# Two attention layers: the second layer's key projection folded into its query projection, batches taken in pairs

## The chip, the core and the metric

One core of a Trainium2 chip runs the whole program. The metric is the device time of one execution in microseconds. The engines are PE (TensorE, matmuls, with PEld its weight loads), ACT (ScalarE), DVE (VectorE), POOL (GpSimd) and SP (SyncE, which issues all transfers here).

## What is computed

`x` is 8 batches of 512 channels by 1024 positions (32 x 32). Two attention layers follow each other; both are y = x + out(attention(groupnorm(x))). The first has 8 heads of 64 channels, the second one head of 512, with biases on all projections. Of the reference for the second layer:

```python
h = _group_norm(x, gn_scale, gn_bias)          # 32 groups
q = _conv1x1(h, wq, bq); k = _conv1x1(h, wk, bk); v = _conv1x1(h, wv, bv)
attn = jnp.einsum('bci,bcj->bij', q, k) * c ** (-0.5)
attn = jax.nn.softmax(attn, axis=2)
out = jnp.einsum('bcj,bij->bci', v, attn)
return x + _conv1x1(out, wp, bp)
```

## The kernel before

The program has three stages with a barrier between them, one function each. Every engine's program is written out by hand, and engines meet through semaphores. Matmul operands are split into a high and a low part of float32r (`_hi`, `_lo`), and each product is three matmuls (`three`: high x high, high x low, low x high).

`split_weights` splits the first layer's weights in four groups (ACT `hi(g)`, DVE `lo(g)`, SP stores to DRAM), normalises the first batch, and multiplies the second layer's value and output weights in plain float32 (`prod`, L246), so that value and output projection are one matrix `w_m`. `bias` (L251) holds the folded bias.

`attend_heads` is the first layer. The change leaves its code alone.

`attend_single` is the second layer. It loads and splits `w_k`, `w_q` and `w_m`, and then goes over the batches: batch 0, a hardware loop over batches 1 to 6, batch 7 (`over_batches`). A batch is four units (U) of 256 queries. In PE's order for a batch stand: `project_q(0)`, `project_v(0)`, `project_v(1)`; then for each unit s the scores of its two tiles of 128 queries by 1024 keys, between them the turns (transposes, `turn_item`) of the probabilities of unit s - 1, then `project_q(s + 1)`, and `mixes(s - 1)`, which multiplies the turned probabilities with the values. At the end of the batch PE runs the turns of the last unit, with `project_k` of the *next* batch's four key tiles between them, and then `mixes(3)`.

Projections and scores go through `slot`, two PSUM buffers of 128 x 1024 used in turn. `order` lists the items that use it ("Q", "V", "S", "K", and "GN", group statistics), and `Slots` works out what each item waits for: `wait_free` waits until the item two places before has been read. ACT reads an item first (high part, or the exponential), DVE after it (low part, or the row maximum). `turn` and `mix` are PSUM pairs of their own. `n_hi`, `n_lo` hold the normalised input of one batch; the next batch's is written into them late in a batch (`next_norm`), when only the keys still have to be made from it. `finish(u)` (DVE, L1330) adds bias and residual to the four mixed tiles of a unit.

Of the kernel before, what the change touches and what calls it, by code (L numbers as in the profile page):

```python
# [5 lines left out]
ALU = mybir.AluOpType  # L23
# [5 lines left out]
P = 128  # L29
# [18 lines left out]
CHUNKS = W_Q1  # L48

# [20 lines left out]
class Slots:  # L70
# [22 lines left out]
    def slot(self, it):  # L93
        return self.pos[it] % 2
# [17 lines left out]
    def wait_free(self, eng, act_released, dve_released, b, it):  # L112

        n = self.pos[it] - 2
        if n < 0 and isinstance(b, int) and b == 0:
            kind = self.pre[n][0]
# [21 lines left out]
def split_weights(nc, x, w_in, v_in, t_in, scratch, w_m_dram, vecs, tables, b2, norm, n_hi, n_lo):  # L138


    with ExitStack() as ctx:
# [11 lines left out]
        w_m = sb("w_m_raw", [P, KT, C])  # L153
# [9 lines left out]
        prod_done, bias_done, b2_done = sem("w_prod_done"), sem("w_bias_done"), sem("w_b2")  # L163
        prod_copied, prod_stored = sem("w_prod_copied"), sem("w_prod_stored")
# [4 lines left out]
        def _(sp):  # L169
# [14 lines left out]
            sp.dma_start(wp[:], w_in[:, W_P1:W_P1 + KT, :]).then_inc(pair_in, 16)  # L184
            for g in range(GROUPS_OF_4):
                store(g)
                if g + 2 < GROUPS_OF_4:
                    load(g + 2)
            sp.wait_ge(prod_copied, 1)
            sp.dma_start(w_m_dram, w_m[:]).then_inc(prod_stored, 16)  # L190
            for k in range(2):
                sp.wait_ge(stored[k], 16 * (GROUPS_OF_4 // 2))
            sp.wait_ge(prod_stored, 16)

        @block.scalar
        def _(act):
# [13 lines left out]
            nc.scalar.activation(w_m[:], prod[:, :, :], ACT.Copy).then_inc(prod_copied, 1)  # L210

        @block.vector
        def _(dve):
# [17 lines left out]
            for g in range(2, GROUPS_OF_4):  # L231
                lo(g)
            dve.wait_ge(bias_done, 1)
            nc.vector.tensor_tensor(b2[:], bias[:, 0:KT], vecs[:, V_BP, :], ALU.add).then_inc(b2_done, 1)
# [3 lines left out]
        def _(pe):  # L238
# [10 lines left out]
            for ot in range(KT):  # L249
                for mt in range(KT):  # L250
                    last = nc.tensor.matmul(bias[:, ot:ot + 1], wp[:, mt, ot * P:(ot + 1) * P],  # L251
                                            vecs[:, V_BV, mt:mt + 1], start=(mt == 0), stop=(mt == KT - 1))
            last.then_inc(bias_done, 1)
# [672 lines left out]
def attend_single(nc, x1, out, w_in, w_m_dram, vecs, b2, ident, norm, n_hi, n_lo):  # L926


    with ExitStack() as ctx:
# [6 lines left out]
        w_q = sb("w_q", [P, KT, 2, HALF], F32R)  # L936
        w_k = sb("w_k", [P, KT, 2, HALF], F32R)
        w_m = sb("w_m", [P, KT, 2, HALF], F32R)
        k_hi = sb("k1_hi", [P, KT, N], F32R)
        k_lo = sb("k1_lo", [P, KT, N], F32R)  # L940
# [8 lines left out]
        y = sb("y", [P, 2, KT, QU])  # L949
        neg_raw = sb("neg_raw", [P, PROBS])  # L950
        neg_max = sb("neg_max1", [P, PROBS])
# [7 lines left out]
        w_loaded = [sem(f"w1_loaded{i}") for i in range(3 * KT)]  # L959
# [7 lines left out]
        scale_passed = sem("scale1_passed")  # L967
        raw_ready = sem("raw_ready")
        max_ready = sem("max1_ready")
# [8 lines left out]
        MEANS_AT, VARS_AT = 1, 2  # L978

        def order(last):  # L980
            items = [("Q", 0), ("V", 0), ("V", 1)]
# [17 lines left out]
        chunks = [(w, kt) for w in (w_k, w_q, w_m) for kt in range(KT)]  # L999
        STAGED = PROBS * N // HALF  # L1000

        def staged(i):

            i %= STAGED
# [5 lines left out]
        def _(sp):  # L1010
# [3 lines left out]
            for i, (w, kt) in enumerate(chunks):  # L1014
                if i >= STAGED:
                    sp.wait_ge(w_lo, i - STAGED + 1)
                source = w_m_dram[:, kt] if w is w_m else w_in[:, (W_K1 if w is w_k else W_Q1) + kt, :]
                sp.dma_start(staged(i), source).then_inc(w_loaded[i], 16)

            def body(b, last):  # L1020
# [34 lines left out]
            over_batches(sp, body)  # L1055
# [4 lines left out]
        def _(pe):  # L1060
            def project_k(r, b, m, n):

                at = m % 2 if n is b else r.slot(("K", m))
                if n is b:
                    if m >= 2:
                        pe.wait_ge(act_released, m - 1)
                        pe.wait_ge(dve_released, m - 1)
                else:
                    r.wait_free(pe, act_released, dve_released, b, ("K", m))
                ms = slice(m * P, (m + 1) * P)  # L1070
                for kt in range(KT):
                    if m == 0:
                        pe.wait_ge(norm.lo_done, n * KT + (B * KT + kt + 1))
                    if m == 0 and n is b:
                        pe.wait_ge(w_lo, kt + 1)
                    for half in range(2):
                        cols = slice(half * HALF, (half + 1) * HALF)
                        mm = three(nc, slot[:, at, cols], w_k[:, kt, 0, ms], w_k[:, kt, 1, ms],
                                   n_hi[:, kt, cols], n_lo[:, kt, cols], kt == 0, kt == KT - 1)
                mm.then_inc(slot_full, 1)  # L1080

            for m in range(KT):
                project_k(ring, 0, m, 0)

            def body(b, last):
                r = ring_last if last else ring

                def project_v(i):

                    r.wait_free(pe, act_released, dve_released, b, ("V", i))  # L1090
                    for jj in range(2):
                        js = slice((2 * i + jj) * P, (2 * i + jj + 1) * P)
                        for kt in range(KT):
                            mm = three(nc, slot[:, r.slot(("V", i)), jj * HALF:(jj + 1) * HALF],
                                       n_hi[:, kt, js], n_lo[:, kt, js], w_m[:, kt, 0, :], w_m[:, kt, 1, :],
# [3 lines left out]
                def project_q(u):  # L1099

                    r.wait_free(pe, act_released, dve_released, b, ("Q", u))
                    cols = slice(u * QU, (u + 1) * QU)
                    for m in range(KT):
                        for kt in range(KT):
                            ms = slice(m * P, (m + 1) * P)
                            mm = three(nc, slot[:, r.slot(("Q", u)), m * QU:(m + 1) * QU],
                                       w_q[:, kt, 0, ms], w_q[:, kt, 1, ms],
                                       n_hi[:, kt, cols], n_lo[:, kt, cols], kt == 0, kt == KT - 1)
                    mm.then_inc(slot_full, 1)

                def scores(u, t, half):
                    if half == 0:
                        r.wait_free(pe, act_released, dve_released, b, ("S", u, t))
                    if t == 0 and half == 0:
# [39 lines left out]
                if isinstance(b, int) and b == 0:  # L1154
                    pe.wait_ge(w_lo, 2 * KT)
                project_q(0)
                if isinstance(b, int) and b == 0:
                    pe.wait_ge(w_lo, 3 * KT)
                project_v(0)
                project_v(1)  # L1160
                for s in range(U):
# [4 lines left out]
                    if s + 1 < U:  # L1166
                        project_q(s + 1)
# [7 lines left out]
                    if s >= 1:  # L1175
                        mixes(s - 1)
# [301 lines left out]
```

## Time and profile before

| what | us |
|---|---|
| timed runs, median of 3 (lowest, highest) | 3824.71 (3823.82, 3825.13) |
| span of the profiled execution, first to last instruction | 3817.1 |
| PE busy | 3618.0 (95% of the span) |
| DVE, ACT, POOL busy | 2178.6, 2055.4, 993.5 |
| mean granted clock of PE | 0.994 |
| second layer's first load issued at | 2472.04 |

The span is inside the time of an execution; the timed runs are 7.6 us (median) longer than the span of the profiled one. The mean busy shares mix three stages, so each stage is read from its own stretch.

### The profile page before, as it was taken

The numbers are of one execution on the slowest core, as the hardware profiler recorded it, in microseconds if no ns is written. First come the engines' busy times: TensorE is split into PE (matmuls) and PEld (weight loads), VectorE is DVE, ScalarE is ACT, GpSimd is POOL, SyncE is SP. The second block draws the span as 40 slices with busy tenths as digits, with TensorE's granted clock in tenths as the row PEclk, the third lists the DMA queues.
The fourth block names the chain that finished last, engine by engine and source line by source line (L and its number), as shares of the span: only waits on it lengthen the run. The fifth ranks groups of instructions, "written<-read, shape, count | busy, mean of one in ns | idle before, by whom it ended". The sixth has DMA issues, their size and how long they took to land. (4 is left out here: it accounts for less than half of the span.)

```text
span 3817.1 us, 66476 instructions
## 1 busy us (share of the span) xinstructions
PE 3618.0 (95%) x23168; PEld 3165.5 (83%) x23168; DVE 2178.6 (57%) x3698; ACT 2055.4 (54%) x3954; POOL 993.5 (26%) x820
## 2 busy tenths in 40 slices
PE   6998999999999999999999899899999999999999
PEld 4887887888788788788788788789889898888988
DVE  4885785686587488488488578533333333333422
ACT  3885786687588488488488578522222121221211
POOL 2333333234144134134233333301011010101100
PEclk8999999999999999999999999999999999999999
DMA  5102112111211211301210210211111111112101
GB/s 238 51 29 100 46 34 90 50 34 55 86 34 40 101 34 34 112 29 34 90 51 29 100 45 29 83 51 54 46 67 45 56 39 52 56 43 67 45 23 34
DMA packets 83239, 222.82 MB, mean 58 GB/s; under 512 B 6608, under 2 KB 39504, under 8 KB 81488
## 3 DMA queue, kind: packets, MB, share of 16 engines
q1 hardware_dynamic: 82896, 218.28, 17.1%
q8 instruction: 211, 3.46, 0.4%
q14 instruction: 132, 1.08, 0.1%
HBM read 175.26 MB, written 42.99 MB: 57 GB/s over the span
## 5 line engine op out<-in xcount | busy, mean ns | idle before, releaser
L889 POOL TENSOR_SCALAR probs<-probs,inverse 128x1024 f32<-128x1024 f32 x512 | 575.7, 1125 | 1273.1 <-DVE inverse L818 1270.9
L717 ACT ACTIVATE probs<-slot,neg_max 128x1024 f32<-128x1024 f32 x512 | 570.7, 1115 | 448.0 <-DVE neg_max L812 443.5
L822 DVE TENSOR_TENSOR pt_lo<-turn,pt_hi 128x512 fp32r<-128x512 f32 x1024 | 691.4, 685 | 92.0 <-ACT pt_hi L723 89.0
L607 PE MATMUL turn<-tables,probs 128*128 128x128 f32 x4096 | 630.4, 276 | 40.2 <-DVE pt_lo L822 39.5
L812 DVE TENSOR_REDUCE neg_max<-slot 128x1 f32<-128x1024 f32 x512 | 622.8, 1216 | 27.1 <-PE slot L596 18.0
L607 PEld LDWEIGHTS turn<-tables,probs 128*128 128x128 f32 x4096 | 470.4, 140 | 162.6 <-DVE pt_lo L822 78.3
L723 ACT ACTIVATE pt_hi<-turn 128x512 fp32r<-128x512 f32 x1024 | 589.8, 592 | 27.8 <-PE turn L607 18.3
L622 PE MATMUL mix<-pt_hi,vt 128*128 128x256 f32 x2048 | 492.2, 321 | 0.2 <-DVE pt_lo L822 0.2
L595 PE MATMUL slot<-k_hi,q_st 128*128 128x512 f32 x1024 | 428.9, 419 | 56.7 <-ACT probs L717 25.1
L622 PE MATMUL mix<-pt_lo,vt 128*128 128x256 f32 x2048 | 409.0, 281 | 0.0
L596 PE MATMUL slot<-k_lo,q_st 128*128 128x512 f32 x1024 | 404.3, 395 | 0.0
L362 PE MATMUL slot<-n_hi,w_qk 128*128 128x256 f32 x1024 | 301.5, 294 | 55.9 <-ACT probs L717 23.9
L1394 POOL TENSOR_SCALAR probs<-probs,inverse 128x1024 f32<-128x1024 f32 x64 | 71.8, 1122 | 1076.1 <-DVE inverse L1317 1076.1
L622 PEld LDWEIGHTS mix<-pt_lo,vt 128*128 128x128 f32 x2048 | 315.0, 189 | 0.0
L622 PEld LDWEIGHTS mix<-pt_hi,vt 128*128 128x128 f32 x2048 | 309.3, 191 | 0.4 <-DVE pt_lo L822 0.4
L362 PE MATMUL mix<-pt_hi,v_hi 128*128 128x256 f32 x1024 | 291.7, 285 | 4.5 <-DVE y L1330 3.1
L595 PEld LDWEIGHTS slot<-k_hi,q_st 128*128 128x128 f32 x1024 | 192.6, 188 | 120.5 <-ACT probs L717 60.4
L364 PE MATMUL mix<-pt_hi,v_lo 128*128 128x256 f32 x1024 | 289.7, 283 | 0.0
L363 PE MATMUL mix<-pt_lo,v_hi 128*128 128x256 f32 x1024 | 289.7, 283 | 0.0
L364 PE MATMUL slot<-n_hi,w_qk 128*128 128x256 f32 x1024 | 289.3, 283 | 0.0
L363 PE MATMUL slot<-n_lo,w_qk 128*128 128x256 f32 x1024 | 288.7, 282 | 0.0
L1230 ACT ACTIVATE pt_hi<-turn 128x512 fp32r<-128x512 f32 x128 | 76.2, 597 | 333.3 <-PE turn L1132 333.3
(121 smaller groups left out, 7251.4 us busy)
## 6 DMA issues: line engine op xcount, KB each, us to landing
x_in<-x SPq DMA_DIRECT2D x120, 512.0 KB, 3.6
w_qk<-w_split_dram SPq DMA_DIRECT2D x64, 512.0 KB, 3.6
w_vo<-w_split_dram SPq DMA_DIRECT2D x64, 512.0 KB, 4.9
probs<-x SPq DMA_DIRECT2D x32, 512.0 KB, 4.2
x<-probs SPq DMA_DIRECT2D x32, 512.0 KB, 5.6
y<-x SPq DMA_DIRECT2D x32, 512.0 KB, 3.8
out<-y SPq DMA_DIRECT2D x32, 512.0 KB, 2.9
w_split_dram<-w_split SPq DMA_DIRECT2D x4, 2048.0 KB, 8.9
```

The lines of the kernel that those rows point to most:

```text
L362: nc.tensor.matmul(out, w_hi, m_hi, start=first, stop=False)
L363: nc.tensor.matmul(out, w_hi, m_lo, start=False, stop=False)
L364: return nc.tensor.matmul(out, w_lo, m_hi, start=False, stop=last)
L595: nc.tensor.matmul(out, q_st[:, h % 2, at:at + P], k_hi[:, h % 2, cols], start=True, stop=False)
L596: mm = nc.tensor.matmul(out, q_st[:, h % 2, at:at + P], k_lo[:, h % 2, cols], start=False, stop=True)
L607: mm = nc.tensor.transpose(turn[:, a % 2, jj, t * P:(t + 1) * P], probs[:, (TILES * u + t) % TILES_KEPT, (2 * a + jj) * P:(2 * a + jj + 1) ...
L622: mm = nc.tensor.matmul(mix[:, u % 2, 0:QU], vt[:, 2 * a + jj, u // UNITS, :], part[:, a, jj, :], start=(n == 0 and a + jj == 0), stop=(n ...
L717: nc.scalar.activation(probs[:, k, :], slot[:, r.slot(("S", u, t)), :], ACT.Exp, bias=neg_max[:, k:k + 1], accum_out=total[:, k:k + 1]).th ...
L723: nc.scalar.activation(pt_hi[:, a], turn[:, a % 2], ACT.Copy).then_inc(turn_hi, 1)
L812: nc.vector.tensor_reduce(neg_max[:, k:k + 1], slot[:, r.slot(("S", u, t)), :], AX_X, ALU.max, negate=True).then_inc(max_ready, 1)
L822: nc.vector.tensor_tensor(pt_lo[:, a], turn[:, a % 2], f(pt_hi[:, a]), ALU.subtract).then_inc(turn_lo, 1)
L889: nc.gpsimd.tensor_scalar(probs[:, k, :], probs[:, k, :], inverse[:, k:k + 1], 1.0, ALU.mult, ALU.mult).then_inc(probs_ready, 1)
```

## The change

With wq h + bq and wk h' + bk, a score is h^T (wq^T wk) h' + (wk^T bq)·h' + (wq^T bk)·h + bq·bk. The two last terms depend on the query alone. The changed kernel computes G = wq^T wk once, projects queries with G (bias wk^T bq), and takes scores with the normalised input `n` itself. The terms that depend on the query alone are the same along a row and cancel in the softmax; they are still computed, subtracted from the negated row maximum and added again.

- `split_weights`: loads wq and wk too, transposes both on PE (32 transposes into `prod`, each set copied out by ACT), multiplies them (16 float32 calls), makes two more vectors by one-column products (32 calls), and stores `w_m` and G.
- `attend_single`: no keys, no `w_k`, `w_q`; `w_g` in their place. The normalised input has two buffer pairs, `n_his` and `n_los`, used by odd and even batches, so the loop (`over_pairs`) is over pairs of batches: batch 0, three passes over two batches, batch 7.
- The early query projection ("Q", U): unit 0 of the next batch is projected between the turns at the end of a batch, in four parts.
- `dot_part` (DVE): eight passes over 128 x 1024 sum weight times `n` over the eight pieces that a partition holds; they stand in `finish` of the last unit, two behind each addition (`next_dots`). For batch 0 they run at the layer's start.
- `key_bias_dots` (PE, items "KB"): 2 x 4 products with a column of ones, which sum `dot` over the partitions, between `project_v(0)` and `project_v(1)`; DVE copies them out.
- `maxima` (DVE): two one-column operations where one stood.

The core of the diff (parts that only rename or pass on names are left out):

```diff
         def order(last):
-            items = [("Q", 0), ("V", 0), ("V", 1)]
+            items = [("V", 0), ("KB", 0), ("KB", 1), ("V", 1)]
...
-            return items if last else items + [("K", m) for m in range(KT)]
-
-        pre = [("K", m) for m in range(KT)]
-        ring = Slots(pre, order(False), ("K", "V", "Q", "S"), ("K", "V", "Q", "GN"))
+            return items if last else items + [("Q", U)]
+
+        pre = [("Q", U)]
+        ring = Slots(pre, order(False), ("V", "Q", "S"), ("V", "Q", "GN", "KB"))
...
+                def key_bias_dots(k):
+
+                    r.wait_free(pe, act_released, dve_released, b, ("KB", k))
+                    pe.wait_ge(dot_step, b * DOTS + DOTS)
+                    for t in range(4):
+                        qs = slice((4 * k + t) * P, (4 * k + t + 1) * P)
+                        mm = nc.tensor.matmul(slot[:, r.slot(("KB", k)), t:t + 1], dot[:, qs], turned[:, T_ONES, 0:1],
+                                              start=True, stop=True)
                     mm.then_inc(slot_full, 1)
...
                         mm = three(nc, slot[:, r.slot(("S", u, t)), cols], q_hi[:, kt, qs], q_lo[:, kt, qs],
-                                   k_hi[:, kt, cols], k_lo[:, kt, cols], kt == 0, kt == KT - 1)
+                                   n_his[par][:, kt, cols], n_los[par][:, kt, cols], kt == 0, kt == KT - 1)
...
                 project_v(0)
+                key_bias_dots(0)
+                key_bias_dots(1)
                 project_v(1)
...
+                if not last:
+                    r.wait_free(pe, act_released, dve_released, b, ("Q", U))
+                    pe.wait_ge(norm.lo_done, b * KT + (B * KT + 2 * KT))
                 for a in range(TURNS):
                     turn_item(U - 1, a)
                     if not last:
-                        project_k(r, b, a, b + 1)
+                        mm = project_q(U, r.slot(("Q", U)), 1 - par, [a])
+                        if a == KT - 1:
+                            mm.then_inc(slot_full, 1)
                 mixes(U - 1)
...
+            def dot_part(n, par, i):
+
+
+                part = f((n_his if i < KT else n_los)[par][:, i % KT])
+                weight = turned[:, T_QBK, i % KT:i % KT + 1]
+                if i == 0:
+                    step = nc.vector.tensor_scalar(dot[:], part, weight, turned[:, T_BOTH, 0:1], ALU.mult, ALU.add)
+                else:
+                    dve.wait_ge(dot_step, n * DOTS + i)
+                    step = nc.vector.scalar_tensor_tensor(dot[:], part, weight, dot[:], ALU.mult, ALU.add)
+                step.then_inc(dot_step, 1)
```

Three places in the order of the built programs. First PE in `split_weights`, before (`w_v`, `w_p` are the second layer's value and output weights):

```order
0 L237 UNCONDITIONAL_BRANCH [waits barrier_Pool_Activation_PE_DVE_SP_release]
1 L307 MATMUL first_group<-norm_mean_var,tables 128x4 [waits norm_tiles,small_in]
2 L323 MATMUL first_group<-norm_var,tables 128x4 [waits norm_chain]
3 L246 MATMUL w_prod<-w_p,w_v 128x512 [waits w_pair_in]
4 L246 MATMUL w_prod<-w_p,w_v 128x512 x15
5 L251 MATMUL w_bias<-vecs,w_p 128x1 x16
6 L141 UNCONDITIONAL_BRANCH
```

And after, the same place of PE:

```order
3 L255 MATMUL w_prod<-w_p,w_v 128x512 [waits w_pair_in]
4 L255 MATMUL w_prod<-w_p,w_v 128x512 x15
5 L262 MATMUL w_bias<-vecs,w_p 128x1 x16
6 L275 MATMUL w_prod<-tables,w_q 128x128 [waits w_prod_copied,w_qk_in]
7 L275 MATMUL w_prod<-tables,w_q 128x128 x15
8 L275 MATMUL w_prod<-tables,w_k 128x128 [waits w_rows_copied]
9 L275 MATMUL w_prod<-tables,w_k 128x128 x15
10 L282 MATMUL w_prod<-w_k_rows,w_q_rows 128x512 [waits w_rows_copied]
```

All of it reuses the four banks of `w_prod`, so every piece waits for ACT's copy of the piece before; behind the last row stand 15 more calls and the 32 one-column calls, and then the barrier.

Second, PE at the start of a batch in the loop of the second layer, between the last product of `project_v(0)` and the first of `project_v(1)`, before:

```order
6097 L363 MATMUL slot<-w_m,n_hi 128x512
6098 L364 MATMUL slot<-w_m,n_lo 128x512
6099 L60 REGISTER_ALU
6100 L60 REGISTER_ALU [waits act1_released]
6101 L362 MATMUL slot<-w_m,n_hi 128x512 [waits dve1_released]
6102 L363 MATMUL slot<-w_m,n_hi 128x512
```

And after (the product with `key_bias_dot` is KB 0 first, then KB 1):

```order
5763 L397 MATMUL slot<-w_m,n_lo 128x512
5764 L46 REGISTER_ALU
5765 L46 ISA [waits act1_released]
5766 L1136 ISA [waits dve1_released]
5767 L1139 MATMUL slot<-turned_vecs,key_bias_dot 128x1 [waits dot_step]
5768 L1139 MATMUL slot<-turned_vecs,key_bias_dot 128x1 x3
5769 L46 REGISTER_ALU
5770 L46 REGISTER_ALU [waits act1_released]
5771 L1139 MATMUL slot<-turned_vecs,key_bias_dot 128x1 [waits dot_step,dve1_released]
5772 L1139 MATMUL slot<-turned_vecs,key_bias_dot 128x1 x3
5773 L46 REGISTER_ALU
5774 L395 MATMUL slot<-w_m,n_hi 128x512 [waits dve1_released]
```

Before, the waits in row 6100 and 6101 are for readers of the query projection, one item further back. Now the waits in rows 5770 and 5771 are for the readers of V 0, the item that PE ended just before.

Third, DVE at the end of a batch, before (in the loop):

```order
1645 L1321 TENSOR_TENSOR pt_lo<-turn,pt_hi 128x512 [waits turn1_hi]
1646 L1276 REGISTER_ALU
1647 L1277 SCALAR_TENSOR_TENSOR k_lo<-slot,vecs,k_hi 128x1024 [waits act1_released]
...
1657 L1321 TENSOR_TENSOR pt_lo<-turn,pt_hi 128x512 [waits turn1_hi]
1658 L1276 REGISTER_ALU
1659 L1277 SCALAR_TENSOR_TENSOR k_lo<-slot,vecs,k_hi 128x1024 [waits act1_released]
1660 L1330 SCALAR_TENSOR_TENSOR y<-mix,b,y 128x256 [waits mix1_full,y_loaded1]
1661 L1330 SCALAR_TENSOR_TENSOR y<-mix,b,y 128x256 [waits mix1_full] x3
```

And after (of batch 0, which has no register rows between):

```order
1499 L1371 TENSOR_TENSOR pt_lo<-turn,pt_hi 128x512 [waits turn1_hi] x4
1500 L1307 SCALAR_TENSOR_TENSOR q_lo<-slot,turned_vecs,q_hi 128x256 [waits act1_released]
1501 L1307 SCALAR_TENSOR_TENSOR q_lo<-slot,turned_vecs,q_hi 128x256 x3
1502 L1380 SCALAR_TENSOR_TENSOR y<-mix,b,y 128x256 [waits mix1_full,y_loaded1,norm_lo_done]
1503 L1318 TENSOR_SCALAR key_bias_dot<-n_hi,turned_vecs 128x1024
1504 L1321 SCALAR_TENSOR_TENSOR key_bias_dot<-n_hi,turned_vecs,key_bias_dot 128x1024 [waits dot_step]
1505 L1380 SCALAR_TENSOR_TENSOR y<-mix,b,y 128x256 [waits mix1_full]
1506 L1321 SCALAR_TENSOR_TENSOR key_bias_dot<-n_hi,turned_vecs,key_bias_dot 128x1024 [waits dot_step] x2
1507 L1380 SCALAR_TENSOR_TENSOR y<-mix,b,y 128x256 [waits mix1_full]
1508 L1321 SCALAR_TENSOR_TENSOR key_bias_dot<-n_lo,turned_vecs,key_bias_dot 128x1024 [waits dot_step] x2
1509 L1380 SCALAR_TENSOR_TENSOR y<-mix,b,y 128x256 [waits mix1_full]
1510 L1321 SCALAR_TENSOR_TENSOR key_bias_dot<-n_lo,turned_vecs,key_bias_dot 128x1024 [waits dot_step] x2
```

The four key passes are gone; the query's low part and eight passes on the dot buffer are new there, the latter between the additions that free the mix buffers.

## Rows read from the trace of the kernel before

**Rows 1.** The page's first part: busy us (share of span), instructions.

```profile
span 3817.1 us, 66476 instructions
...
PE 3618.0 (95%) x23168; PEld 3165.5 (83%) x23168; DVE 2178.6 (57%) x3698; ACT 2055.4 (54%) x3954; POOL 993.5 (26%) x820
```

**Rows 2.** PE's waits, 2440 to 3817 us: total, times, longest.

```profile
PE slot L362 <- issue: 8.0, 7, 1.7
```

**Rows 3.** Windows, PE, a batch's tail: stretch, length, busy (records), clock, DMA.

```profile
2962.70:2986.90 24.20, 24.20 (x115) 1.00 0.06 22
```

**Rows 4.** The chain that ended last, last batch's turns: start, us, what.

```profile
3796.94 0.45 PE turn L1132 x4
3797.41 0.60 ACT pt_hi L1230
3798.04 0.70 DVE pt_lo L1321
3798.79 0.67 PE turn L1132 x4
```

**Rows 5.** Timeline at the end of a V tile: start, us, engine.

```profile
2849.60 0.39 PE L362 MATMUL slot<-k_hi,q_hi 128*128 128x512 f32 x1
2849.80 1.03 ACT L1209 ACTIVATE v_hi<-slot 128x1024 fp32r<-128x1024 f32 x1 [4.58 <-PE slot L364]
...
2850.86 1.23 DVE L1291 TENSOR_TENSOR v_lo<-slot,v_hi 128x1024 fp32r<-128x1024 f32 x1 [4.38 <-ACT v_hi L1209]
```

**Rows 6.** Timeline of the weight preparation, 19 to 54 us.

```profile
19.07 17.04 PE L246 MATMUL w_prod<-w_p,w_v 128*128 128x512 f32 x32 [0.97 <-DMA w_p<-w_in]
...
32.52 3.60 PE L246 MATMUL w_prod<-w_p,w_v 128*128 128x512 f32 x8
...
33.73 1.91 ACT L201 ACTIVATE w_split<-w_raw 128x2048 fp32r<-128x2048 f32 x1 [5.28 <-DMA w_raw<-w_in]
...
35.95 4.15 PE L251 MATMUL w_bias<-vecs,w_p 128*128 128x1 f32 x32
36.15 1.88 ACT L210 ACTIVATE w_m_raw<-w_prod 128x2048 f32<-128x2048 f32 x1 [0.51 <-PE w_prod L246]
39.77 0.52 SPq L190 DMA_DIRECT2D w_m_dram<-w_m_raw  x1
...
49.18 0.80 SPq L477 DMA_DIRECT2D w_qk<-w_split_dram  x2
```

**Rows 7.** VectorE's groups by form, second layer: busy us, mean ns, idle before.

```profile
L1330 DVE SCALAR_TENSOR_TENSOR y<-mix,b,y 128x256 f32<-128x256 f32 x128 | 61.3, 483 | 203.0 <-PE mix L364 202.8
...
L1277 DVE SCALAR_TENSOR_TENSOR k_lo<-slot,vecs,k_hi 128x1024 fp32r<-128x1024 f32 x32 | 41.1, 1284 | 138.2 <-ACT k_hi L1195 138.2
```

**Rows 8.** Timeline of the second layer's start, VectorE and ScalarE.

```profile
2479.70 2.71 DVE L1272 TENSOR_TENSOR w_q<-probs,w_q 128x512 fp32r<-128x512 f32 x4
...
2507.63 1.66 DVE L1299 SCALAR_TENSOR_TENSOR q_lo<-slot,vecs,q_hi 128x256 fp32r<-128x256 f32 x4 [4.77 <-ACT q_hi L1215]
...
2517.23 1.03 ACT L1209 ACTIVATE v_hi<-slot 128x1024 fp32r<-128x1024 f32 x1 [4.58 <-PE slot L364]
```

**Rows 9.** Windows, PE: stretch, length, busy (records), clock, DMA share, GB/s.

```profile
2476.30:2479.30 3.00, 2.94 (x7) 0.50 0.96 313
...
53.30:59.30 6.00, 5.94 (x28) 0.50 0.92 373
...
38.90:39.40 0.50, 0.50 (x5) 0.50 1.23 524
3797.00:3802.00 5.00, 2.61 (x20) 1.00 0.30 105
```

**Rows 10.** Windows, all engines, early in the weight preparation: last two DMA share, GB/s.

```profile
20.00:25.00 5.00, 5.00 (x7) 2.02 (x6) 2.31 (x6) 2.99 (x3) 2.13 (x2) 1.00 0.98 415
25.00:30.00 5.00, 5.00 (x13) 2.16 (x12) 5.00 (x3) 3.45 (x3) 4.37 (x2) 1.00 1.03 441
```

**Rows 11.** Timeline, VectorE, beside GpSimd's part of the norm.

```profile
2950.78 2.64 DVE L352 TENSOR_SCALAR x_in<-x_in,norm_a,norm_b 128x1024 f32<-128x1024 f32 x1 [0.40 <-ACT n_hi L346]
```

More of the change, by code:

```diff
@@ L923, in _, with over_pairs, attend_single @@
             over_batches(pool, body)
-def attend_single(nc, x1, out, w_in, w_m_dram, vecs, b2, ident, norm, n_hi, n_lo):
+def over_pairs(eng, body):
+    body(0, 0, False)
+    with eng.Fori(0, (B - 2) // 2, 1) as i:
+        body(i * 2 + 1, 1, False)
+        body(i * 2 + 2, 0, False)
+    body(B - 1, 1, True)
+def attend_single(nc, x1, out, pairs_dram, b2, turned, ident, norm, n_hi, n_lo):
     with ExitStack() as ctx:
@@ L1012, in load_x, with body @@
                 sp.dma_start(x_in[:, i % 2], x1[b, i * P:(i + 1) * P, :]).then_inc(x_loaded[i % 2], 16)
[L1014 to L1020, printed above, removed]
+            for i, (w, which, kt) in enumerate(chunks):
+                sp.dma_start(staged(i), pairs_dram[:, which, kt]).then_inc(w_loaded[i], 16)
+            def body(b, par, last):
                 def residual(u):
@@ L1060, in _, with project_q, body @@
         def _(pe):
[L1061 to L1085, printed above, removed]
+            def project_q(u, at, par, ms=range(KT)):
+                cols = slice((u % U) * QU, (u % U + 1) * QU)
+                for m in ms:
+                    for kt in range(KT):
+                        rows = slice(m * P, (m + 1) * P)
+                        mm = three(nc, slot[:, at, m * QU:(m + 1) * QU], w_g[:, kt, 0, rows], w_g[:, kt, 1, rows],
+                                   n_his[par][:, kt, cols], n_los[par][:, kt, cols], kt == 0, kt == KT - 1)
+                return mm
+            pe.wait_ge(norm.lo_done, B * KT + KT)
+            pe.wait_ge(w_lo, KT)
+            project_q(U, 0, 0).then_inc(slot_full, 1)
+            pe.wait_ge(w_lo, 2 * KT)
+            def body(b, par, last):
                 r = ring_last if last else ring
@@ L1187, in split_hi, with q_his, body @@
             def split_hi(i):
[L1188 removed]
+                w, which, kt = chunks[i]
                 act.wait_ge(w_loaded[i], 16)
                 nc.scalar.activation(w[:, kt, 0, :], staged(i), ACT.Copy).then_inc(w_hi, 1)
[L1192 to L1196 removed]
+            def q_his(at):
+                for m in range(KT):
+                    done = nc.scalar.activation(q_hi[:, m], slot[:, at, m * QU:(m + 1) * QU], ACT.Identity,
+                                                bias=turned[:, T_KBQ, m:m + 1])
+                done.then_inc(act_released, 1)
             for i in range(2 * KT):
                 split_hi(i)
[L1200 to L1204 removed]
+            act.wait_ge(slot_full, 1)
+            q_his(0)
+            def body(b, par, last):
                 r = ring_last if last else ring
@@ L1261, in body @@
                     turn_his(U - 1, a)
-                    if not last:
-                        k_his(r, b, a, b + 1)
-            over_batches(act, body)
+                if not last:
+                    act.wait_ge(slot_full, r.full(b, ("Q", U)))
+                    q_his(r.slot(("Q", U)))
+            over_pairs(act, body)
         @block.vector
@@ L1380, in body @@
                     turn_los(U - 1, a)
-                    if not last:
-                        k_los(r, b, a, b + 1)
-                finish(U - 1)
-            over_batches(dve, body)
+                if not last:
+                    dve.wait_ge(act_released, r.act_done(b, ("Q", U)))
+                    q_los(r.slot(("Q", U)))
+                    dve.wait_ge(norm.lo_done, b * KT + (B * KT + 2 * KT))
+                finish(U - 1, None if last else next_dots)
+            over_pairs(dve, body)
         @block.gpsimd
         def _(pool):
-            def body(b, last):
+            def body(b, par, last):
                 r = ring_last if last else ring
```

206 lines of the change are left out of this document (122 added, 84 removed).

## Prediction

> **What bounds the kernel now.** I read the page first. PE is busy for 95% of the span of 3817.1 us [rows 1], so the question for every edit is whether it takes time out of PE's own row or only out of an engine that PE does not wait for. Then I listed PE's waits from 2440 us on, which is the second layer: the largest kind inside the loop is "issue", 8.0 us in all, against some 1,340 us of layer [rows 2]. So this layer is a queue of matmuls that runs without holes, and its length is the sum of them. The two places where that is not so are the weight preparation ahead of the first layer and the start of the second layer; both are changed, and I read them from timelines.
>
> **What is removed.** The key projection is 96 matmuls of 512 columns for each batch. At a batch boundary they stand between the four turns of the last unit; that stretch lasts 24.20 us with PE busy throughout [rows 3]. Four turns of 0.45 us [rows 4] are in it and stay, so the keys cost 24.20 - 4 x 0.45 = **22.4 us** a batch, 5.60 us for each of the four tiles of 24 matmuls (0.233 us a matmul of 512 columns, half that for 256). Scores read the normalised input in place of the keys: same shapes, same count. The query projection has the same count too: 48 matmuls of 256 columns for a unit, with the folded matrix; only the one for unit 0 moves to the boundary before.
>
> **What the move uncovers.** Between the turns now stand 12 matmuls of 256 columns, 12 x 0.117 = 1.40 us, where 5.60 us stood. What they have to cover is the way of a turned tile through ScalarE and VectorE: from PE's end at 3797.39 to PE's next start at 3798.79 is 1.40 us in the last batch, where nothing covers it [rows 4]. So cover and need are equal; I add nothing, and the mixes start at most some tenths later. For seven boundaries: 7 x 22.4 = 156.8 us less.
>
> **What is added in each batch.** The new items KB 0 and KB 1 share the ring of two slots. KB 0 takes the slot of the early query projection and is free to go; KB 1 takes the slot of V 0, and the order of the changed PE shows its wait for both readers of V 0, which has only just ended. Behind it on PE stands V 1, and behind that everything. The row of such a release: a V tile ended at 2849.60 (the next tile's first matmul), its VectorE read ended at 2850.86 + 1.23 = 2852.09, that is 2.49 us later [rows 5]. KB 0 runs inside that wait. KB 1 itself is four float32 products with one column. The nearest row is the bias product: 32 records, two for each call, in 4.15 us [rows 6], so 0.26 us a call and 1.04 us for four. V 1 then starts 2.49 + 1.04 = **3.53 us** after V 0's end, where it followed at once before. Bounds: 2.5 us if KB 1 were free, 4.1 us if its products take twice as long as the row.
>
> The eight passes of VectorE that make the dot product stand among the four additions of the last unit. A two-tensor pass over 128x1024 took 1.284 us with one operand in PSUM and an addition 0.483 us [rows 7]; I take 1.28 for each pass. VectorE begins the first addition some 3.45 us after the mixes start, since the query's low part comes first (ScalarE's part, which I take to last about as long, 1.8 us with its hand-over, then VectorE's 1.66 us [rows 8]); four groups of 0.48 + 2 x 1.28 = 3.05 us end at 15.6 us. PE wants the dots after its mixes (4 x 2.8 us) and V 0 (5.6 us), at 16.8 us. They are hidden by **1.2 us**, and an addition is never late for the buffer that a mix waits for (the first ends at 3.9 us, the third mix starts at 5.6 us). The two extra one-column operations in each row maximum delay the exponential, but there PE has the next 5.6 us tile to do: nothing.
>
> So a boundary changes by -22.4 + 3.5 = -18.87 us, seven times **-132.1 us**.
>
> **The loop.** A loop of six passes over one batch jumps back five times; with two batches in a body there are three passes and two jumps. PE's waits for issue at layer 2's body starts sum to 8.0 us, the longest 1.7 [rows 2]. Three fifths of it go: **-4.8 us** (bounds 0 and -8).
>
> **Start of the second layer.** Before, V 1 of batch 0 starts at 2517.23 - 0.2 - 5.60 = 2511.4 us (its ScalarE read starts 0.2 us after its end [rows 5, 8]). After, PE can start when the four parts of the folded weight are split, when VectorE now begins the next weight, 2479.70 [rows 8]. The array is at 0.50 there: after an idle stretch it stayed at 0.50 for 3.0 us from 2476.3, and for 6.0 us from 53.3 after a longer one [rows 9]. With the first, the query projection takes 5.6 + 1.5 = 7.1 us, V 0 ends at 2492.4. VectorE's chain is longer: splits until 2482.41 [rows 8], dots 8 x 1.28 until 2492.7, the query's low part until 2494.3, V 0's until 2495.6. Then KB 1, and V 1 starts at 2496.7: **-14.7 us**, batch 0's key-bias wait included (bounds -14.0 and -15.5).
>
> **The weight preparation.** This is the price. It is a stage of its own between barriers: the first layer's loads start at 49.18 [rows 6], and nothing of the first layer overlaps it. Two loads of 1 MB more stand ahead of the last pieces of the first layer's weights; at the 441 GB/s that the queues moved [rows 10], or the 415 of its neighbours, they cost about 5 us. ScalarE's last split, which waits for such a load and starts at 33.73 [rows 6], moves to 38.8, ends at 40.7, and the copy of the first product behind it ends at 42.6. Only then may PE use the four banks again. From there a chain in which each link waits for the one before: 16 transposes (0.45/4 us each at full clock [rows 4]; the clock had fallen to 0.50 at 38.9 [rows 9], so 3.6 us), a copy (0.51 + 1.88 us [rows 6]), 16 transposes, a copy, the product of 16 calls (17.04 us, as the product that is there [rows 6]), and then 32 one-column calls. Those: the same calls ran 2.95 us at full clock and 1.2 us at half, which makes 0.111 us a record at full; 64 records with the same 2.95 us of grace take 11.2 us. 42.6 + 2 x (3.6 + 2.39) + 17.04 + 11.2 = 82.8, and with the additions behind it 84. The store of the folded matrix ends about as late: product end 71.6, copy 2.39, and 9.4 us from a store's issue to the next stage [rows 6], 83.4. **+34.8 us.** Bounds: transposes at 1.8 us, the product at 8 records in 3.60 us [rows 6] (14.4), the columns at 7.1 and a quick store give +24; all at half clock (28.8 and 14.2) gives +49.
>
> **Sum.** -132.1 - 4.8 - 14.7 + 34.8 = -116.8 us. The profiled execution's span is 3817.1; the timed runs lie at 3823.8 to 3825.1, a constant 7.6 us more, so 3824.7 - 116.8 = **3707.9 us**, 3.1% less. All unknowns at one end give 3690 and 3732. A measurement of this kernel tells 0.2% (7.6 us) from no change.
>
> **Rivals.**
>
> *The key-bias gap costs the clock.* Around each KB wait PE has 3.5 us with nothing but one-column products. The bias product, which is such work, lost the clock 2.95 us after the big product ended [rows 6, 9]. If each gap drops it for the 3.0 to 6.0 us seen above, 1.5 to 3.0 us are lost eight times: 3720 to 3732. Against it: in the last batch, from 3797 to 3802, PE was busy for 2.61 of 5.00 us in bursts and stayed at 1.00 [rows 9]. The Trainium skill, "TensorE: Matmul & The Clock Gate", Part 1, says that the half rate is the array's default state and that activity releases it; by that rule a gap filled with one-column products is at risk, and the time would be this rival's. 15%.
>
> *The dots are late.* One single-tensor pass over 128x1024 took 2.64 us in the stretch where GpSimd works on the same kind of data [rows 11]. If the dots took that, the four groups last 23.0 us and end at 26.5, 9.7 us after PE wants them, seven times: 3776. Against it: GpSimd has no work at a boundary; its part of the norm is due before the tail. 6%.
>
> *Slower.* The gain that is left is 116.8 us, 14.6 us for each of the eight gaps. A stretch at half clock loses half its length, so the kernel is slower if the clock stays at 0.50 for more than 29 us behind each gap: 3825 and more. For it: that the gap comes back in every batch. Against it: it came back after 3.0 and 6.0 us of work at the two places where it was down [rows 9]. 3%.
>
> *The fold gains nothing* would need PE to be covered by something else in this layer; its waits leave no room for that [rows 2]. 1%.
>
> **Chances.** My forecast, with 3690 to 3732 as its own ends, 75%. I give 3692 to 3732 as range: it holds nearly all of the forecast and the clock rival. Faster by more than 0.2%: the forecast, the first two rivals, 96%; within 0.2%: 1%; slower: 3%.
>
> **What would show it.** No row writes keys; VectorE shows eight passes on the dot buffer in each batch, near 1.28 us and ended before KB 0. PE's wait ahead of KB 1 is about 1.5 to 2.5 us with VectorE as its releaser, eight times, and the granted clock stays at 1.00 behind it. A batch of the layer gets shorter by some 19 us. The first layer's first load is issued near 84 us, not 49. PE's waits for issue in the second layer come at two body starts. I am wrong if the preparation runs on past 95 us, if the clock falls in the gaps, or if the dots make KB 0 wait.

## The result, and the profile after

| | before | after |
|---|---|---|
| median, us (lowest to highest; 4 runs each) | 3824.27 (3822.59 to 3825.13) | 3743.77 (3720.29 to 3745.09) |
| span of the profiled execution, us | 3817.1 | 3743.0 |

The ratio is 0.9776 (95% interval 0.9758 to 0.9794): faster by 2.2%. The forecast was 3708, with a range of 3692 to 3732; the time lies 12 us above its upper end. The prediction was wrong in size, by 36 us.

The first part of the page after, which answers to [rows 1]: PE has 512 matmuls fewer, and its busy time fell by 97.5 us, yet the span by 74.1 only.

```profile
span 3743.0 us, 65284 instructions
...
PE 3520.5 (94%) x22656; PEld 3088.2 (83%) x22656; DVE 2233.3 (60%) x3810; ACT 2027.5 (54%) x3921; POOL 993.7 (27%) x820
```

To see which stage fell short, I cut both spans at SP's first load of each layer. SP's queue after:

```profile
79.30 0.80 SPq L510 DMA_DIRECT2D w_qk<-w_split_dram  x2
...
2505.46 2.70 SPq L1061 DMA_DIRECT2D probs<-w_pairs_dram  x6
```

Before, these loads were issued at 49.18 [rows 6] and, from the same view of the trace before, at

```profile
2472.04 2.24 SPq L1018 DMA_DIRECT2D probs<-w_in  x5
```

V 1 of batch 0 ends 0.2 us ahead of its ScalarE read. That read started at 2517.23 before [rows 8]; after:

```profile
2538.28 1.03 ACT L1246 ACTIVATE v_hi<-slot 128x1024 fp32r<-128x1024 f32 x1 [10.14 <-PE slot L397]
```

| part of the span | forecast, us | measured, us |
|---|---|---|
| weight preparation | +34.8 | 79.30 - 49.18 = +30.1 |
| first layer | 0 | 2426.2 - 2422.9 = +3.3 |
| second layer up to V 1 of batch 0 | -14.7 | 32.6 - 45.0 = -12.4 |
| rest of the second layer | -136.9 | 1204.9 - 1300.0 = -95.1 |
| sum | -116.8 | -74.1 |

The miss is 42.7 us of span, and 41.8 of it lie in the rest of the second layer. PE's waits from 2470 us on, which answer to [rows 2] (the engine and line that waited, what ended it: us in all, times, longest):

```profile
PE mix L395 <- DVE y L1380: 13.1, 7, 2.0
...
PE slot L1139 <- DVE v_lo L1337: 9.5, 6, 1.6
PE slot L395 <- issue: 3.3, 2, 1.7
PE slot L1139 <- DVE q_lo L1307: 1.8, 1, 1.8
PE slot L1139 <- issue: 1.6, 1, 1.6
```

The waits for issue at the loop's jumps fell from 8.0 to 3.3 us, in two. The three rows of L1139 are the key-bias waits of the eight batches, 12.9 us, which were forecast: six ahead of KB 1 as shown below, one ahead of KB 0 of batch 0 (1.8 us), and the last row, which is KB 1 of the last batch (it starts at 3599.51) and no jump. The first row was not forecast. Its counterpart in the trace before:

```profile
PE mix L362 <- DVE y L1330: 3.1, 7, 0.5
```

**The key-bias gap.** The timeline at a boundary (start, us, engine; in brackets the idle time ahead and what ended it):

```profile
2679.13 0.39 PE L397 MATMUL slot<-w_m,n_lo 128*128 128x512 f32 x1
...
2679.36 0.95 PE L1139 MATMUL slot<-turned_vecs,key_bias_dot 128*128 128x1 f32 x8
2679.55 1.02 ACT L1246 ACTIVATE v_hi<-slot 128x1024 fp32r<-128x1024 f32 x1 [15.67 <-PE slot L397]
2680.61 1.22 DVE L1337 TENSOR_TENSOR v_lo<-slot,v_hi 128x1024 fp32r<-128x1024 f32 x1 [3.47 <-ACT v_hi L1246]
...
2681.89 1.87 PE L1139 MATMUL slot<-turned_vecs,key_bias_dot 128*128 128x1 f32 x8 [1.59 <-DVE v_lo L1337]
...
2683.62 0.77 PE L395 MATMUL slot<-w_m,n_hi 128*128 128x512 f32 x1
```

V 0 ends at 2679.36 and V 1 starts at 2683.62: 4.26 us where 3.53 were forecast. The wait is as forecast; KB 1 took 1.87 us, twice KB 0. (The eight gaps took 3.44 to 4.26 us.) The windows of PE over the same place and over the mixes of the unit before (length, busy and records, granted clock, DMA share, GB/s) say why, and answer to [rows 9]:

```profile
2679.30:2681.80 2.50, 1.00 (x9) 0.99 0.97 358
2681.80:2688.80 7.00, 6.91 (x21) 0.51 0.27 89
2688.80:2695.00 6.20, 6.20 (x29) 1.00 0.00 0
2645.50:2647.30 1.80, 0.01 (x1) 1.00 0.00 0
2647.30:2650.80 3.50, 3.49 (x17) 0.55 0.00 0
```

Behind the gap PE is busy, but at 0.50 (the 1.2 GHz level): 7 us in which it does 3.5 us of work. I read the clock of the whole layer in windows of 1 us and added up what they lack to 1.00. Behind the eight KB gaps 20.4 us are lost, 1.7 or 3.4 each. The mixes lose 1.7 in six of the seven batches before the last, 10.2 in all. The last batch loses 1.7 behind a wait of 1.41 us for its last turns; the kernel before has that wait too, 1.42 us at 3801.46, and kept 1.00. Before, nothing was lost in this layer behind its start.

**The mixes that wait.** The last two rows above are PE standing still for 1.80 us and then at 0.55. The timelines of GpSimd and VectorE ahead of that:

```profile
2642.76 2.40 POOL L390 TENSOR_TENSOR n_lo<-x_in,n_hi 128x1024 fp32r<-128x1024 f32 x1 [0.63 <-DVE x_in L385]
```

```profile
2642.60 1.21 DVE L1353 TENSOR_REDUCE neg_raw<-slot 128x1 f32<-128x1024 f32 x1
2643.85 1.32 DVE L1358 TENSOR_TENSOR neg_full<-neg_raw,key_bias 128x1 f32<-128x1 f32 x1
2645.21 0.21 DVE L1361 TENSOR_SCALAR neg_max<-neg_full,key_bias 128x1 f32<-128x1 f32 x1
2646.69 0.16 DVE L1367 RECIPROCAL inverse<-total 128x1 f32<-128x1 f32 x1 [1.27 <-ACT probs L1253]
2646.77 0.88 DVE L1380 SCALAR_TENSOR_TENSOR y<-mix,b,y 128x256 f32<-128x256 f32 x2
```

The added one-column subtraction takes 1.32 us here. It ends at 2645.17; GpSimd's operation, which began before it, ends at 2645.16. The addition that the third mix waits for is queued behind it (and behind the exponential that it delays), so PE stands. Over the layer:

```profile
L1358 DVE TENSOR_TENSOR neg_full<-neg_raw,key_bias x64: 159/160/1332, 2545.1 to 3711.1; 128x1 f32<-128x1 f32 x64
```

Seven of the 64 take 1.32 to 1.33 us, one in each of batches 0 to 6. These seven are also the only ones that begin inside an operation of GpSimd, and each ends within 0.02 us of that operation's end. The Trainium skill, "SBUF — State Buffer", section "Who interferes with whom", says that a VectorE instruction with two SBUF inputs contends with a GpSimd instruction that reads SBUF, and that the later one of such a pair blocks until the first is done. This trace agrees, with 1.33 against 0.16 us, for an operand of a single column.

From these pieces: clock behind V 1 of batch 0, 18.7 + 10.2 + 1.7 us; the mixes' wait, 10.0 more than before. That is 40.6, of the 41.8 us that the rest of the layer fell short; the other 1.2 are not placed.

### The profile page after: what moved, and what is told of

Same layout as the page of the kernel before. It is cut to its first block and busy times, and to the rows that moved or that the text cites. A ratio compares the mean times of both kernels' runs of the same rounds, so it can differ in the third digit from the quotient of the medians.

```text
span 3743.0 us, 65284 instructions
## 1 busy us (share of the span) xinstructions
PE 3520.5 (94%) x22656; PEld 3088.2 (83%) x22656; DVE 2233.3 (60%) x3810; ACT 2027.5 (54%) x3921; POOL 993.7 (27%) x820
## 5 line engine op out<-in xcount | busy, mean ns | idle before, releaser
L395 PE MATMUL mix<-pt_hi,v_hi 128*128 128x256 f32 x1024 | 297.2, 290 | 14.5 <-DVE y L1380 13.1
```

The source lines that it names most:

```text
L395: nc.tensor.matmul(out, w_hi, m_hi, start=first, stop=False)
```

## The experiments

Each ran five times beside the kernel before (median of nine 3823.47 in the first four, 3824.23 in the others). The theory: the miss is two places, the KB gap and the held subtraction, each with its clock. The rivals: the clock falls for the one-column products themselves, whether PE waits or not; or the mixes wait for something other than the subtraction.

**Key-bias products outside the ring.** They go to a free column of the `turn` pair, with semaphores of their own, so that no release of V 0 is waited for. The products stay.

```diff
-            items = [("V", 0), ("KB", 0), ("KB", 1), ("V", 1)]
+            items = [("V", 0), ("V", 1)]
...
-                        mm = nc.tensor.matmul(slot[:, r.slot(("KB", k)), t:t + 1], dot[:, qs], turned[:, T_ONES, 0:1],
-                                              start=True, stop=True)
-                    mm.then_inc(slot_full, 1)
+                        mm = nc.tensor.matmul(turn[:, k, 0, t:t + 1], dot[:, qs],
+                                              turned[:, T_ONES, 0:1], start=True, stop=True)
+                    mm.then_inc(kb_full, 1)
```

> The changed kernel, but the one-column products of the key bias go to the turn buffers, which are idle there, and not through the two slots; V 1 then waits for nothing. The products themselves, the dots and all else stay. Theory A (the wait for the readers of V 0 makes the hole, and the hole costs the clock): PE's wait of 1.6 us ahead of KB 1 is gone, 8 x 1.6 = 13 us, and so are the half-clock stretches behind it, which cost about 20 us and slow KB 1 itself by 0.1 to 0.9 us each: about 3743.8 - 35 = 3709 us, no stretch at 0.50 behind V 0. Rival (2 us of one-column products lower the clock by themselves, as the bias product does in the weight preparation): only the 13 us go, about 3731 us, and the stretches at 0.50 stay. The half-clock stretches in the mixes of the last unit stay under both.

Measured: 3705.22 (3701.64 to 3707.68), ratio 0.969 (0.9676 to 0.9703). The sixteen records of the products and what follows them, in PE's windows:

```profile
2675.40:2677.30 1.90, 1.90 (x18) 1.00 1.01 374
2677.30:2684.30 7.00, 7.00 (x32) 1.00 0.34 112
```

The same products without a wait between them leave the clock at 1.00. Of the eight stretches one is left, in batch 0, and there PE still waits, for the dots:

```profile
PE turn L1140 <- DVE key_bias_dot L1322: 0.9, 1, 0.9
```

So the products without the wait do not cost the clock, and the rival is out. Whether the wait would cost it without the products is not shown: at the loop's jumps of the kernel before PE waited five times for 1.4 to 1.7 us and stayed at 1.00. The mixes still wait, 12.9 us in seven, as this theory has it, but their half-clock stretches fell from six to three, which it does not have. In the traces 12.0 us of the key-bias waits and 25.5 of the clock are gone.

**The subtraction in a form with one tensor.**

```diff
-                    nc.vector.tensor_tensor(neg_full[:, k:k + 1], neg_raw[:, k:k + 1], of_keys, ALU.subtract
+                    nc.vector.tensor_scalar(neg_full[:, k:k + 1], neg_raw[:, k:k + 1], of_keys, None, ALU.subtract
```

> The changed kernel, but the new operation in the row maximum is a tensor_scalar with the key bias as its scalar (one tensor operand) where it was a tensor_tensor (two). Theory B (the two-tensor form is held until GpSimd's norm piece ends, 1.33 us where the others take 0.16, and so the addition that frees the mix buffer is late): no such operation takes over 0.3 us, the wait of the mixes for the addition falls from 1.8 to about 0.7 us a batch, and the half-clock stretches behind it go: 7 x 1.1 + about 10 = 18 us less, about 3726 us. Rival (any further operation in the maximum's chain makes the addition late, whatever its form): at most 1 us a batch less and the stretches stay, 3737 to 3744 us.

Measured: 3717.70 (3714.1 to 3721.29), ratio 0.9726 (0.9713 to 0.9739). VectorE and GpSimd at the place that answers to the one above, and PE's waits there:

```profile
2640.15 0.21 DVE L1358 TENSOR_SCALAR neg_full<-neg_raw,key_bias 128x1 f32<-128x1 f32 x1
2640.39 0.21 DVE L1361 TENSOR_SCALAR neg_max<-neg_full,key_bias 128x1 f32<-128x1 f32 x1
```

```profile
2639.06 2.41 POOL L390 TENSOR_TENSOR n_lo<-x_in,n_hi 128x1024 fp32r<-128x1024 f32 x1 [0.63 <-DVE x_in L385]
```

```profile
PE mix L395 <- DVE y L1380: 5.1, 7, 0.8
```

The subtraction begins at the same point of GpSimd's operation and takes 0.21 us, here and in all 64. The wait of the mixes falls from 13.1 to 5.1 us, and the clock stays up there in every batch. The gain, 26 us, is more than expected, because the KB stretches fell too, from eight to five: whether a gap of the same length costs the clock was not the same in every batch, and why not I have not settled. In the traces 8.0 us of the mixes' wait and 18.7 of the clock are gone. (Both gains are taken from the first median of the changed kernel, 3743.77. With the five executions further below its nine have a median of 3738.04, which makes the gains 32.8 and 20.3.)

**Both edits.**

> The two edits together. If A and B hold and the two holes are independent: the sum, about 3743.8 - 35 - 18 = 3691 us, and a mean granted clock at or over 0.99. If the clock's loss is one pool that either hole can trigger, less than the sum: 3700 to 3710 us.

Measured: 3692.28 (3691.25 to 3695.21), ratio 0.966 (0.9646 to 0.9673). PE's waits in its second layer show neither key-bias products nor long mixes:

```profile
PE slot L395 <- issue: 2.9, 2, 1.5
PE mix L395 <- DVE y L1381: 5.1, 7, 0.8
```

Behind the layer's start 1.7 us of clock are left, of 32.3, in the last batch. The two edits together gave 51.5 us (45.8 from the median of nine). Singly they gave 38.6 and 26.1; the sum is larger because with either edit some of the other place's half-clock stretches went too. In the traces the 51.5 are 12.9 of the key-bias waits, 8.0 of the mixes' wait and 30.6 of the clock. So the two places with their clock are the cause of the miss in the layer.

**No key-bias term at all.** In this kernel, in the padded one that follows and in the last one the term that the dots, the KB products and the subtraction handle is left out. It is a constant along each row of the softmax, so the output is the same.

```diff
-            items = [("V", 0), ("KB", 0), ("KB", 1), ("V", 1)]
+            items = [("V", 0), ("V", 1)]
...
-            bias_columns(1, wk_rows, V_BQ)
-            bias_columns(2, wq_rows, V_BK).then_inc(bias_done, 1)
+            bias_columns(1, wk_rows, V_BQ).then_inc(bias_done, 1)
...
-                    nc.vector.tensor_scalar(neg_max[:, k:k + 1], neg_full[:, k:k + 1], of_keys, SCALE, ALU.add, ALU.mult
+                    nc.vector.tensor_scalar(neg_max[:, k:k + 1], neg_raw[:, k:k + 1], SCALE, None, ALU.mult
```

> The changed kernel without the key bias: no dots, no KB items, two operations in the row maximum as before the change, and 16 one-column calls fewer in the weight preparation. The term left out cancels in the softmax. If A and B name all of the loss: 8 x (4.2 us of hole and products) = 34, about 20 and 12 for the clock, 10 for the additions that are late, and 4 us in the preparation: about 3665 us, with clock stretches at 0.50 in the second layer only at its start. If something else in the change (the moved query projection, the second buffer pair, the loop over pairs) has a share in the loss, it stays over 3680 us.

Measured: 3684.13 (3679.97 to 3685.07), ratio 0.9636 (0.9623 to 0.9649): 19 us more than expected, and where the rival would put it. But the second layer is not where the 19 us are: it lasts 1168.9 us, with no half clock behind its start. The first layer lasts 2436.7 us, though its code is untouched. PE's waits there, and one of them in PE's timeline:

```profile
PE slot L391 <- issue: 19.6, 5, 4.2
```

```profile
690.99 0.58 PE L391 MATMUL slot<-n_lo,w_qk 128*128 128x256 f32 x1 [4.17 <-issue]
```

Once at each jump back of that layer's loop PE waits some 4 us and nothing that the profile shows holds it. Before, 5.7 us in two waits for issue stood in the whole layer; after the change, 2.5 in one. (At the other jumps of those two traces PE waits as well, 2.0 to 3.6 us, for readers on ScalarE or VectorE.)

**The same, with the code moved.** If the place of the loop in PE's program matters, sixteen one-column calls more ahead of it should bring the waits back to what they were, although they are work.

```diff
             bias_columns(0, wp, V_BV)
+            bias_columns(2, wp, V_BV)
```

> The kernel without key bias, with 16 one-column calls put back on PE (the first bias columns computed a second time into unused columns) at a place of the weight preparation where PE waits anyway; nothing of the first layer's code differs. Theory C: the five waits for issue of 3.6 to 4.2 us in the first layer's loop, which only the kernel without key bias shows, come from where the loop's code lies, since 16 calls fewer stand ahead of it; with them put back, the waits go and the median falls from 3684 by 12 to 15 us to about 3671. Rival (the waits come from something else that the edit did, or from chance): 3680 to 3688.

Measured: 3670.17 (3668.81 to 3675.41), ratio 0.9598 (0.9585 to 0.9611). PE's waits for issue in the first layer:

```profile
PE slot L624 <- issue: 2.6, 1, 2.6
```

The first layer is back at 2422.3 us. PE waits at the other four jumps too, but for readers:

```profile
PE slot L624 <- ACT probs L746: 27.2, 24, 3.3
```

With the shorter waits beside them, the five jumps cost 30.1 us in the one trace and 15.4 in the other, and that is what the layer lost and got back. The padding made the preparation 7.1 us longer (its next stage starts at 79.59 in place of 72.46), and the kernel is 14 us faster all the same. The Trainium skill, "Runtime: NRT & Kernel Launch", section "Instruction fetch mechanics", says that instructions are prefetched in sequence and that a taken branch to a target outside the present window has to wait for a fetch. The traces agree as far as they go, with 3.6 to 4.2 us at each jump of the one for which the profile shows no other reason; no view here shows the fetch itself. What it is about the place that matters stays open: the last kernel below has still fewer calls ahead of this loop, and in this layer it shows no wait for issue at all.

**The changed kernel once more,** for its spread.

> The changed kernel as it is, for its spread. If the stretches at half clock depend on how the holes fall against the clock's own rhythm, runs of one program differ by several us where the kernel before differs by 3: 3715 to 3746 us over five runs. If they are fixed by the program, all five lie within 5 us of 3744.

Measured: 3736.81 (3730.45 to 3744.88), where the kernel before spread over 3.6 us beside it. In the first runs of the changed kernel the one of 3720.29 had a mean granted clock of 0.988, the three at 3742.68 to 3745.09 had 0.982 to 0.984. So what the gaps cost in clock changes from execution to execution, and with it the time. Which gaps they are in the faster executions is not shown, as of these five only the one of 3744.88 was traced.

**Without the transposes too.** The weights are laid out as they are stored, so the chain of two transposes and two copies ahead of the product goes; and ScalarE copies the first product out ahead of its last split.

```diff
-            for g in range(2, GROUPS_OF_4):
-                hi(g)
+            hi(2)
             act.wait_ge(prod_done, 1)
             nc.scalar.activation(pairs[:, M_V], prod[:, :, :], ACT.Copy).then_inc(prod_copied, 1)
...
+            hi(3)
...
-            for n, w in enumerate((wq, wk)):
-                if n == 0:
-                    pe.wait_ge(prod_copied, 1)
-                else:
-                    pe.wait_ge(rows_copied, n)
...
+            pe.wait_ge(prod_copied, 1)
...
-        w_qk, w_v, w_o, contraction_first(host("L1_conv_wq").T), contraction_first(host("L1_conv_wk").T),
+        w_qk, w_v, w_o, contraction_first(host("L1_conv_wq")), contraction_first(host("L1_conv_wk")),
```

> The kernel without key bias, with the two matrices of the fold laid out by the host so that they need no transposes (as the value matrix already is), and the copy of the first product ahead of the last split on ScalarE. If the preparation is the chain that I summed (copy, transposes, copy, transposes, copy, product, columns), it loses 42.5 to 36.8 for the start of the second product and 9.5 us of transposes and copies: 15 us, the first layer's loads at about 58 us, the median at 3684 - 15 = 3669 us, or about 3656 if the waits for issue in the first layer go as well. If the loads or the stores bound the preparation instead, it gains under 5 us.

Measured: 3654.52 (3653.47 to 3657.77), ratio 0.9557 (0.9544 to 0.957): the fastest of all, 2.2% under the changed kernel beside it (3736.81). PE's and SP's rows of its preparation:

```profile
39.41 16.38 PE L261 MATMUL w_prod<-w_k,w_q 128*128 128x512 f32 x32
55.62 4.75 PE L252 MATMUL w_bias<-vecs,w_k 128*128 128x1 f32 x32
```

```profile
62.04 0.80 SPq L488 DMA_DIRECT2D w_qk<-w_split_dram  x2
```

The product begins some 2.6 us later than expected, and the next stage at 62.04, where 58 was expected: 10.4 us ahead of the kernel without key bias (72.46), not 15. The time, 29.6 us less than that kernel's, is near the 3656 of the second case, because the waits for issue in the first layer went as well, 13.3 us of that layer. From the padded kernel, which has no such waits either, it is 17.5 us less of preparation, of which 15.7 show in the time.

## Why the prediction was right in part and wrong in size

**Wrong: "The two extra one-column operations in each row maximum delay the exponential, but there PE has the next 5.6 us tile to do: nothing."** This step looked at who waits for the maximum and not at what is queued behind it on VectorE, nor at who else uses what it reads. The subtraction reads two tensors, and begins inside GpSimd's part of the norm once in each of seven batches; it is held 1.17 us, the additions behind it are late, and the mixes wait: 10.0 us more than before, and 10.2 of clock behind the waits. The trace before had the signs: the addition was already 0.4 us late there, so the place had no slack. I had even used, against the rival of late dots, that GpSimd has no work at a boundary; the same question was not asked of the maxima. Making the operation single-tensor took 26 us off.

**Wrong: the clock in the KB gap.** I gave its fall 15%, against a stretch of 5.00 us with 2.61 busy that stayed at 1.00 [rows 9]. It fell in all eight gaps of the profiled execution. That row was not the nearest one: its longest wait is 1.42 us, with no one-column products beside it. And it is one execution: in the changed kernel's trace the same wait of the last batch lost 1.7 us. The Trainium skill, "TensorE: Matmul & The Clock Gate", Part 1, says that the half rate is the default state and that activity releases it. The trace agrees in direction: 0.51 from 2681.80 on, behind the wait. The prediction's reading, that a gap filled with one-column products is at risk, holds for the gap with its wait, not for the products alone, which kept 1.00. The rival's sum, 12 to 24 us for the eight, was right (20.4 measured, the slower KB 1 inside it). With the wait gone, 38.6 us came back, 12.0 of them the wait's own length.

**Mis-sized terms.** The gap, 3.53 us, measured 3.44 where KB 1 ran at full clock and up to 4.26 where it did not. The preparation, +34.8, measured +30.1. Its steps in PE's rows:

```profile
42.51 3.65 PE L275 MATMUL w_prod<-tables,w_q 128*128 128x128 f32 x16 [4.28 <-ACT w_pairs L208]
48.12 1.97 PE L275 MATMUL w_prod<-tables,w_k 128*128 128x128 f32 x16 [1.97 <-ACT w_q_rows L211]
...
52.06 15.70 PE L282 MATMUL w_prod<-w_k_rows,w_q_rows 128*128 128x512 f32 x32 [1.97 <-ACT w_k_rows L211]
...
67.59 4.11 PE L262 MATMUL w_bias<-vecs,w_k_rows 128*128 128x1 f32 x32
```

The chain starts at 42.51, forecast 42.6. The second transposes ran at full clock (1.97, forecast 3.6), the product took 15.70 in place of 17.04, and the columns 4.11 and 6.96 us, 11.1 in all for 11.2. The store was no late link (SP's wait for it ended some 5 us ahead of PE's last column). The start of the layer, -14.7, measured -12.4, with 1.7 of the difference in batch 0's half-clock stretch. The first layer's +3.3 us was not foreseen and not followed up; with the same code that layer took 2421.3 to 2426.2 us in the traces of the kernels with the key bias. The lower end of the forecast was not the sum of its own bounds, which come to 3686 and not 3690.

The constant of 7.6 us was none: in the changed kernel's four executions span and time lie 1.8 to 1.9 us apart, so most of the 7.6 must be the distance of one execution to the median of others. With 1.9 the same sum would have given 3702: by luck, this slip brought the forecast nearer to the time.

**Right:** no row writes keys, and PE is busy through the changed tail, so the 22.4 us a batch went. The loop's jumps gave 4.7 us (8.0 to 3.3), forecast 4.8. The moved query projection covers the turns: PE is busy for all of 26.40 us, from just ahead of the last unit's turns into KB 0.

```profile
2653.60:2680.00 26.40, 26.40 (x202) 1.00 0.23 71
```

Seven of a batch's eight dot passes took the 1.28 us that was forecast, the first 0.81, and KB 0 waited for none of them; only at the layer's start did it wait, 1.77 us, for the query's low part that stands behind them on VectorE.

```profile
L1321 DVE SCALAR_TENSOR_TENSOR key_bias_dot<-n_lo,turned_vecs,key_bias_dot x32: 1274/1285/1285, 2521.9 to 3593.4; 128x1024 f32<-128x1024 f32 x32
```

With both causes taken out, the kernel lies at 3692.28, 16 us under the forecast, so the sum without them was near but not exact. Its span is 10.2 us shorter than forecast. Its gaps, 1.70 us each where 3.53 were forecast, make 7 x 1.83 = 12.8 of that, as the wait that the forecast had priced is gone; smaller terms go the other way. The rest of the 16 is mostly the constant.

## What to carry to other kernels

Before an added small operation is costed at nothing, list what is queued behind it on its own engine and what other engine works on the same memory at that moment: a one-column operation cost some 20 us here, its clock included, and the eight full passes beside it one wait of 1.77 us. A wait of 1.6 us on the engine that sets the end costs its own length and can cost the clock behind it, in one batch and not in the next, so give a new small product a buffer of its own, not a place in a ring whose release it must await. And when code ahead of a hardware loop changes its length, look at the loop's jumps again.

## What was not expected of the hardware

- A subtraction of two 128x1 operands took 1.33 us, to the end of a GpSimd operation that began before it; with the second operand given per partition as a scalar it took 0.21 us beside the same operation.
- Sixteen matmul calls fewer or more ahead of a loop changed what its five jumps back cost, 30.1 us of PE's waits against 15.4 (19.6 against 2.6 of them for issue).
- Runs of one program spread over 14 us (3730.45 to 3744.88), with a mean granted clock of 0.987 in the fastest and 0.983 in the slowest; with the two causes removed they spread over 4 us, at 0.991 to 0.992.
